# A six-stage transformer block on one core: work at the stage boundaries reordered, zeroing and first norms moved

### What is the reference?

```python
ln = _layernorm
x = x + window_attention(ln(x), w_qkv, w_out)                 # A: 16 heads of 64, window 32, rotated
x = x + cross_attention_top32(ln(x), ctx, ...)                # B: one head of 128, softmax over the 32 best of 154
x = x + fp4_gated_ffn(ln(x), w_gate, w_up, w_down)            # C: quantized in blocks of 16, inner width 352
x = x + performer(ln(x), ...)                                 # D: 6 layers, 16 heads of 8, causal linear attention, ffn 512
x = x + cross_attention(ln(x), ctx, ctx, ...)                 # E: 16 heads of 8, softmax over 154
x = x + local_transformer(ln(x), ...)                         # F: 6 layers: shifted tokens, l2-normed rotated window
                                                              #    attention (16 heads of 64), then layer norm and gelu ffn
```

### What was edited?

The diff reorders the lists of the engines around the boundaries; no arithmetic of the six stages is changed, but for the inverse of the softmax denominators in E, which ScalarE now makes as exp(-ln(v)) in place of VectorE's reciprocal.

- B: the transposes and values of the first tiles are issued before the second half's projections are done with, and the transposes of C's weights move into the middle of the tile loop (banks 0, 1, 5 instead of 0, 1, 2). The second half's output is added inside C's first quantization, and the second norm of C follows that quantization.
- D: the eight blocks `Vz` are zeroed by eight DMAs from a host-made array of zeros, 128 x 2176 float32 each (1114 KB), issued once A has ended. The layer's first weights are loaded once B has ended. The norm of `b` = 0 is begun inside C, that of `b` = 1 inside D's first half.
- E: the norm, projections and head-spread keys (`KB`) of `b` = 0 move into D's last half. Those of `b` = 1, and the output of `b` = 0, move between the steps of E. Its zeroing goes to GpSimd.
- F: its weights are loaded once D has ended, its zeroing goes to GpSimd, and the norm, shift and table scaling of `b` = 0 move into E; the output of E's `b` = 1 and the norm of F's `b` = 1 run inside F's first unit, by hooks in its head and projections.
- Areas of `big` and of `fix` are moved so that what is written early overlaps nothing in use.

The lists of ScalarE are reordered to match. The core of the diff:

```diff
@@ -919,20 +924,23 @@
             norm_pe(pe, "B1", 1, 7, x[:, cols(1)], (x_new.at(("A", 1)),))
-            b_qkv_pe(pe, 1)
-            b_score_pe(pe, 1)
-            c_w_pe(pe)
             for n in range(TILES + 1):
+                if n == TILES - 2:
+                    b_out_pe(pe, 0)
                 if n == TILES - 1:
                     norm_mean_pe(pe, "C1", 0, 4, x[:, cols(0)], (x_new.at(("B", 0)),))
                 if n < TILES:
                     b_turn_pe(pe, n)
+                if n == 0:
+                    b_qkv_pe(pe, 1)
+                    b_score_pe(pe, 1)
+                if n == TILES:
+                    norm_var_pe(pe, "C1", 0, 4)
                 if n > 0:
-                    if n == TILES:
-                        norm_var_pe(pe, "C1", 0, 4)
                     b_values_pe(pe, n - 1)
-                if n == TILES - 2:
-                    b_out_pe(pe, 0)
+                if n == NT:
+                    c_w_pe(pe)
+            c_xn_pe(pe, 0)
             b_out_pe(pe, 1)
...
@@ -1030,9 +1040,8 @@
             norm_sub_dve(dve, "C1", 0, 4, x[:, cols(0)])
+            norm_mul_dve(dve, "C1", 0)
             b_norm_dve(dve, 1)
-            norm_mul_dve(dve, "C1", 0)
-            out_dve(dve, "B", 1, Bb[:, 3:4], B_Y[1])

...
@@ -1145,12 +1158,15 @@
                     last.then_inc(*full[k].mark(("C", b, "h", t)))
+                if b == B - 1:
+                    norm_mean_pe(pe, "D0", 0, 4, x[:, cols(0)], (x_new.at(("C", 0)),))
                 pe.wait_ge(*turned4.at(("h", b, NT - 1)))
                 take(pe, 3)
                 for ch in range(3):
                     m = min(128, I0 - 128 * ch)
                     last = pe.matmul(ps[:, 3, :], dT[0:m, ch, :], hT[0:m, ch, :], start=ch == 0, stop=ch == 2)
                 last.then_inc(*full[3].mark(("C", b, "y")))
+            norm_var_pe(pe, "D0", 0, 5)

...
@@ -1220,20 +1238,30 @@
         def c_dve(dve):
-            norm_sub_dve(dve, "C1", 1, 7, x[:, cols(1)])
-            c_x_dve(dve, 0)
-            norm_mul_dve(dve, "C1", 1)
+            c_x_dve(dve, 0, lambda: out_dve(dve, "B", 1, Bb[:, 3:4], B_Y[1]))
+            norm_dve(dve, "C1", 1, 7, x[:, cols(1)])
             c_x_dve(dve, 1)
             c_h_dve(dve, 0)
             c_hq_dve(dve, 0)
             c_h_dve(dve, 1)
             c_hq_dve(dve, 1)
             c_out_dve(dve, 0)
+            norm_sub_dve(dve, "D0", 0, 4, x[:, cols(0)])
+            step(dve, dve_step, dve.memset(den_eps, 1e-6))
+            dve.wait_ge(d_const, 64)
+            d_om_dve(dve, 0)
             c_out_dve(dve, 1)
-
+            norm_mul_dve(dve, "D0", 0, o[:, cols(0)])
+            dve.wait_ge(*normed.at(("D0", 0)))
+            dve.sem_inc(o_ready, 1)
+
+
+        E_OUT = (3, 5)

         def e_max_pe(pe, b):
             for t in range(NT):
+                if (b, t) == (1, 1):
+                    e_y_pe(pe, 0)
                 for j in range(2):
...
@@ -1294,30 +1322,44 @@
-        def e_pe(pe, before):
+        def e_y_pe(pe, b):
+            out_pe(pe, "E", b, Ew[:, 3, :], aT, b_ctx.at(("E", b)), E_OUT[b])
+
+        def e_pe(pe):
             for b in range(B):
-                norm_pe(pe, "E1", b, b, x[:, cols(b)], wait=(x_new.at((before, b)),))
-            for b in range(B):
-                qkv_pe(pe, "E", b, Ew)
                 pe.wait_ge(*q_ready.at(("E", b)))
                 pe.wait_ge(*kb_ready.at(b))
                 e_max_pe(pe, b)
+                if b == 0:
+                    norm_mean_pe(pe, "E1", 1, 6, x[:, cols(1)], (x_new.at(("D", 1)),))
+                else:
+                    norm_mean_pe(pe, "F0", 0, 6, x[:, cols(0)], (x_new.at(("E", 0)),))
                 pe.wait_ge(*vv_ready.at(("E", b)))
                 e_score_pe(pe, b, 0)
+                if b == 0:
+                    norm_var_pe(pe, "E1", 1, 7)
+                else:
+                    norm_var_pe(pe, "F0", 0, 7)
                 for i in range(5):
                     if i < 4:
                         e_score_pe(pe, b, i + 1)
                     e_out_pe(pe, b, i)
-                out_pe(pe, "E", b, Ew[:, 3, :], aT, b_ctx.at(("E", b)))
+                if b == 0:
+                    qkv_pe(pe, "E", 1, Ew)
...
@@ -1328,35 +1370,67 @@
+                act.wait_ge(*full[7].at(("E", b, "o", 1)))
+                step(act, act_step, act.activation(rd, ps[:, 7, :], ACT.Ln))
+                act.sem_inc(free[7].mark()[0], 1)
+                act.activation(rd, rd, ACT.Exp, scale=-1.0).then_inc(*e_inv.mark(b))
+                if b == 0:
+                    qkv_act(act, "E", 1, Eb)
+                    e_bias_act(act, 0)
...
         def e_dve(dve):
-            dve.wait_ge(*x_new.at(("D", 1)))
-            step(dve, dve_step, dve.memset(mx, 0.0))
-            dve.memset(VE, 0.0)
-            dve.memset(VR, 0.0).then_inc(*vv_one.mark("zero"))
-            for b in range(B):
-                norm_dve(dve, "E1", b, b, x[:, cols(b)])
-            for b in range(B):
-                dve.wait_ge(*k_ready.at(("E", b)))
-                dve.tensor_tensor(KB, kt.unsqueeze(1).to_broadcast([128, 4, S]), hmask.unsqueeze(2).to_broadcast([128, 4, S]), ALU.mult)\
-                    .then_inc(*kb_ready.mark(b))
-                for t in range(NT):
-                    for j in range(2):
-                        dve.wait_ge(*full[4 * j + 3].at(("E", b, t, j)))
-                        dve.tensor_reduce(mx[:, t, :].rearrange("p (r i) -> p r i", r=4)[:, :, 2 * j:2 * j + 2],
-                                          ps[:, 4 * j:4 * j + 4, 0:2 * S].rearrange("p r (i k) -> p r i k", i=2), AX, ALU.max)\
-                            .then_inc(*e_max.mark((b, t, j)))
-                        dve.wait_ge(*e_max.at((b, t, j)))
-                        for r in range(4):
-                            dve.sem_inc(free[4 * j + r].mark()[0], 1)
-                dve.wait_ge(*full[7].at(("E", b, "o", 1)))
-                dve.reciprocal(rd, ps[:, 7, :]).then_inc(*e_inv.mark(b))
-                read(dve, 7, e_inv, b)
-                dve.tensor_tensor(aT, ps[:, 6, :], rd, ALU.mult).then_inc(*e_norm.mark(b))
-                read(dve, 6, e_norm, b)
-                out_dve(dve, "E", b, Eb[:, 3:4])
+            dve.wait_ge(*vv_one.at("zero"))
+            e_max_dve(dve, 0)
+            norm_dve(dve, "E1", 1, 6, x[:, cols(1)])
+            e_divide_dve(dve, 0)
+            e_kb_dve(dve, 1)
+            e_max_dve(dve, 1)
+            norm_sub_dve(dve, "F0", 0, 6, x[:, cols(0)])
+            aside_dve(dve, 0)
+            norm_mul_dve(dve, "F0", 0, x[:, cols(0)])
+            dve.wait_ge(*normed.at(("F0", 0)))
+            shift_dve(dve, 0, (moved, 1))
+            f_tab_dve(dve, 0)
+            e_divide_dve(dve, 1)
+
+        def e_pool(pool):
+            pool.wait_ge(*x_new.at(("D", 0)))
+            pool.memset(mx, 0.0)
+            pool.memset(VE, 0.0)
+            pool.memset(VR, 0.0).then_inc(*vv_one.mark("zero"))
+            pool.wait_ge(*x_new.at(("D", 1)))
+            step(pool, pool_step, pool.memset(xsh[64:128, :, 0:1], 0.0))
+            pool.memset(P, 0.0)
+            pool.memset(V2, 0.0).then_inc(*zeroed.mark("F"))
...
@@ -1571,25 +1650,55 @@
+        def d0_mean_pe(pe):
+            pe.wait_ge(*x_new.at(("C", 1)))
+            pe.matmul(ps[:, 4, :], mean_m[:, :], x[:, cols(1)], start=True, stop=True).then_inc(*full[4].mark(("D0", 1, "mean")))
+
+        def d0_var_pe(pe):
+            pe.wait_ge(*squared.at(("D0", 1)))
+            pe.matmul(ps[:, 5, :], mean_m[:, :], sq[:, 1, :], start=True, stop=True).then_inc(*full[5].mark(("D0", 1, "var")))
+
+        def d0_sq_act(act):
+            act.wait_ge(*centred.at(("D0", 1)))
+            act.activation(sq[:, 1, :], xc[:, 1, :], ACT.Square).then_inc(*squared.mark(("D0", 1)))
+
+        def d0_root_act(act):
+            act.wait_ge(*full[5].at(("D0", 1, "var")))
+            step(act, act_step, act.activation(rs[:, 1, :], ps[:, 5, :], ACT.Ln, bias=eps5[:, 0:1]))
+            act.activation(rs[:, 1, :], rs[:, 1, :], ACT.Exp, scale=-0.5).then_inc(*rooted.mark(("D0", 1)))
+
+        def d0_mul_dve(dve):
+            norm_mul_dve(dve, "D0", 1, o[:, cols(1)])
+            dve.wait_ge(*normed.at(("D0", 1)))
+            dve.sem_inc(o_ready, 1)
...
@@ -1785,25 +1905,39 @@

+        def d_sum_x_dve(dve, b):
+            o_wait(dve, LAYERS, b)
+            dve.tensor_tensor(x[:, cols(b)], x[:, cols(b)], o[:, cols(b)], ALU.add).then_inc(*x_new.mark(("D", b)))
+
         def d_dve_half(dve, h):
             hd, tl = head_of(h), tail_of(h)
             if tl:
                 d_a_dve(dve, *tl)
             if hd:
                 d_qk_dve(dve, *hd)
+            else:
+                for k in range(4):
+                    dve.sem_inc(free[k].mark()[0], 1)
+                d_sum_x_dve(dve, 0)
             if tl:
                 if tl[1] == 0:
                     d_bias_dve(dve, tl[0])
                 d_centre_dve(dve, "D1", *tl, 4, "wo", 0)
+            if not tl:
```

(110 more changed lines are left out.)

178 lines of the change are left out of this document (119 added, 59 removed).

### What did one profiled run look like?

The page is one execution under the profiler, slowest core; times in us unless marked ns, Lnnn a source line. Parts: engine busy times, 40 slices in busy tenths (PEclk is TensorE's granted clock), DMA queues, the critical chain, the costliest instruction groups (busy, mean ns, idle before and its releaser), DMA issues.

```text
span 1825.0 us, 37900 instructions
## 1 busy us (share of the span) xinstructions
PE 1598.0 (88%) x15445; PEld 865.5 (47%) x15445; DVE 1211.4 (66%) x2060; ACT 904.7 (50%) x1581; POOL 583.9 (32%) x546
## 2 busy tenths in 40 slices
PE   7877656999999998676899999999999999989996
PEld 2545324556556654221364454545546454453543
DVE  6685566556656564433777776877867787687773
ACT  2445322453444343223566566666666656656563
POOL 5461000000000000000556455465544646545461
PEclk9998567999999999677899999999999999999998
DMA  7130010000000000002313313142231422314120
GB/s 244 36 98 1 0 30 11 7 20 1 21 20 1 21 1 1 1 1 89 124 43 120 106 44 121 63 125 84 77 124 37 148 76 75 109 52 136 57 82 12
DMA packets 49514, 110.48 MB, mean 61 GB/s; under 512 B 15168, under 2 KB 20032, under 8 KB 48192
## 3 DMA queue, kind: packets, MB, share of 16 engines
q1 hardware_dynamic: 49344, 108.07, 18.2%
HBM read 28.61 MB, written 0.52 MB: 16 GB/s over the span
## 4 chain that ended last, share of the span: by engine, by line
PE 53%; DVE 27%; ACT 9%; issue 5%; DMA 2%; POOL 2%; SPq 1%; DVEq 0%; ACTq 0%
DVE nm L652 4%; PE ps L285 4%; PE ps L290 4%; DVE nm L638 3%; PE ps L1506 3%; PE ps L423 3%; PE ps L413 3%; PE ps L274 3%; PE ps L1557 3%; DVE big L655 2%; PE ps L1566 2%; PE ps L1525 2%; PE ps L396 2%; DMA big<-big 2%; DVE big L1750 2%
## 5 line engine op out<-in xcount | busy, mean ns | idle before, releaser
L699 POOL TENSOR_TENSOR big<-big 128x512 f32<-128x512 f32 x112 | 142.9, 1276 | 903.3 <-DMA big<-big 902.4
L708 POOL TENSOR_TENSOR big<-big,nm 128x384 f32<-128x384 f32 x224 | 189.4, 866 | 186.7 <-DVE nm L645 186.7
L603 DVE TENSOR_TENSOR big<-ps,big 128x512 f32<-128x512 f32 x224 | 153.7, 686 | 84.4 <-ACT sq L485 56.1
L538 ACT ACTIVATE big<-big 128x384 f32<-128x384 f32 x224 | 109.4, 522 | 126.1 <-DVE big L655 125.9
L604 DVE TENSOR_TENSOR big<-ps,big 128x512 f32<-128x512 f32 x224 | 152.6, 681 | 0.0
L413 PE MATMUL ps<-big 128*64 128x64 f32 x3584 | 129.1, 225 | 24.1 <-ACT big L550 23.8
L413 PEld LDWEIGHTS ps<-big 128*64 128x64 f32 x3584 | 115.1, 138 | 64.6 <-ACT big L550 47.5
L1750 DVE TENSOR_TENSOR big<-ps,fix 128x512 f32<-128x512 f32 x192 | 119.2, 683 | 36.4 <-PE ps L1506 36.0
L700 POOL TENSOR_TENSOR big<-big 128x512 f32<-128x512 f32 x112 | 143.1, 1277 | 0.0
L396 PE MATMUL ps<-ident,big 128*128 128x128 f32 x896 | 128.5, 282 | 14.5 <-POOL big L708 12.5
L692 POOL TENSOR_TENSOR big<-big 128x512 f32<-128x512 f32 x84 | 107.1, 1275 | 72.2 <-ACT big L530 72.1
(11 more groups left out here) (286 smaller groups left out, 2892.3 us busy)
## 6 DMA issues: line engine op xcount, KB each, us to landing
big<-big SPq DMA_DIRECT2D x224, 256.0 KB, 2.4
big<-big SPq DMA_DIRECT2D x112, 128.0 KB, 2.4
big<-in_F_w SPq DMA_DIRECT2D x6, 1536.0 KB, 6.7
big<-big SPq DMA_DIRECT2D x84, 64.0 KB, 2.0
big<-in_D_w SPq DMA_DIRECT2D x12, 256.0 KB, 2.9
big<-in_F_wo SPq DMA_DIRECT2D x6, 512.0 KB, 4.4
big<-in_F_w SPq DMA_DIRECT2D x6, 341.0 KB, 3.0
big<-in_A_w SPq DMA_DIRECT2D x1, 1536.0 KB, 11.1
```

The source lines that it names most:

```text
L603: dve.tensor_tensor(tmp[:, i, w, :], ps[:, k, :], tb[:, 2 * w, :], ALU.mult).then_inc(*part.mark((key, b, p, 0)))
L708: pool.tensor_tensor(v, v, nm[:, p % 3, 16 + 4 * h:20 + 4 * h].unsqueeze(2).to_broadcast([128, 4, KW]), ALU.mult)\
```

### How long did it take before?

| what | value |
|---|---|
| median time, runs | 1828.43 us (1827.32 to 1828.60) |
| profiled execution: own time, span | 1826.93 us, 1825.0 us |
| busy share of the span: PE, DVE, ACT, POOL | 88%, 66%, 50%, 32% |
| granted TensorE clock: whole span; 175 to 200; 250 to 275; 400 to 425; 750 to 775; 1100 to 1125 us | 0.938; 0.53; 0.70; 1.00; 0.59; 1.00 |
| idle of DVE in stage B, behind the first half's output | 4.87 us, then 5.26 us |
| end of stage C: last sum on DVE; then "issue" until the next instruction | 264.15 + 0.69 us; 3.81 us |
| Performer: last sum on DVE ends | 735.28 + 0.69 us |
| stage E, first half: last denominator ready | 791.48 us |
| stage F, memsets ahead of its norms (DVE) | 0.91, 2.19 and 3.47 us |
| issue to landing of F's 1536 KB of weights | 6.7 us |

### What was expected?

Serial chains of VectorE, TensorE and ScalarE were taken to bound the stage boundaries, five of which change. 8.5 + 21.5 + 13 + 4 + 25.5 = 72.5 us off 1828.4 gave 1756 us, range 1745 to 1772.

### What happened to the run time?

Faster: a run takes 4.0% less time than it did.

The changed kernel took 1753.26 us (median; 1752.27 to 1755.46), the kernel before 1827.88 us in the same runs: a ratio of 0.9596, 95% interval 0.9579 to 0.9612, or 74.6 us less. The forecast was 1756. The profiled execution has a span of 1751.1 us against 1825.0, 73.9 us less.

A forecast was written before the change was run, and what follows sets the result against it.

The forecast's parts named there:

- First cross attention: First cross attention: transposes begun earlier remove about 10 us of VectorE idling, next stage's second norm returns 1.5; 8.5 us less.
- The step that 10 us of idle time would go: First cross attention: VectorE's 4.87 and 5.26 us idle, placed behind the first half's output, go with earlier transposes.
- Into the Performer: Feed forward to Performer: zeroing, 3.81 us before it and norms leave the chain; 24.4 less 3 returned, taken as 21.5.
- The 3 us for the second norm inside the first half: Performer's first half: the second norm, moved inside it, returns 3 us of the 24.4 us gained.
- Into the second cross attention: Performer's last sum to first maximum: start moves from 752.70 to near 739, 13 us less.
- Between its halves: Second cross attention: reciprocal and serial projection shrink, 7 us less; norm matmuls between scores return 3; net 4.
- Into the rotated passes: Last denominator to first rope multiply: 28 us less by early preparation, 2.5 returned inside the unit; net 25.5.
- The rival of slow zeroing transfers: Performer's start: eight zeroing transfers ahead of its weights run far below 235 GB/s; time about 1836 us; slower given 0.02.
- the 80 us feared: Performer's start: slow zeroing transfers hold its first values 80 us longer than forecast.

### Why was the prediction right, and where its terms missed?

The prediction was 1756 us, 72.5 us less, from work that leaves the serial chain at five boundaries; measured were 1753.3 us, 74.6 less. The main cause is the one it named: zeroing, norms, copies and loads that stood in the chain between two stages no longer stand there. Three parts were put back one at a time. With the Performer's zeroing alone put back on VectorE, the way from the feed forward's first gate multiply to the Performer's first q eviction grew by 17.4 us (a 14.56 us memset and 3.81 us of issue time ahead of it), and the time by 15.4 us. With the Performer's two first norms alone put back, that way grew by 10.3 us and the span by 5.6. With the last boundary alone put back (memsets, norms, shifts, tables and weights ahead of the rotated passes), the span grew by 21.2 us. By the medians the three are worth 42.1 of the 74.6 us. The first cross attention and the two boundaries at and inside the second one were not put back; what they gave is read from one trace of each kernel. The other reading, that a denser TensorE got a higher clock and this made the gain, was tried at the Performer's start alone: 64 idle matmuls raised the granted clock there from 0.57 to 1.00 in the kernel before, and this brought 3.3 us of the 26.2 that the change took out between the feed forward's last sum and the end of the Performer's first half. Elsewhere the share of the clock is open. The long stretches inside the Performer and the rotated passes, at 0.99 in both kernels, did not get shorter. At the boundaries TensorE's busy time fell with the higher clock, by 8.3 us in the first cross attention, 2.3 in the second one's first half and 6.5 on the way into the rotated passes, and up to so much of these gains may be the clock's. The terms one by one, by the two traces:

- **First cross attention, 8.5 forecast, 6.2 measured.** The step that 10 us of idle time would go was too large. VectorE's two waits of 4.87 us (for the first half's inverse) and 5.26 us (for its output projection), both ahead of that output and not behind it, shrank to 3.17 and 1.74, not to nothing: the transposes of the feed forward's weights now stand right ahead of the first half's inverse on ScalarE, whose copies of them wait 2.05 us for TensorE. Besides, this stage's length depends on the granted clock: in six kernels with its changed order it took 64.9 to 68.9 us, with the clock in its middle at 0.81 in the trace of the changed kernel and at 0.50 in that of 68.9 us. So 6.2 is itself uncertain by some 4 us. At 0.50 in this window the stage took 72.0 us in the old order (the kernel before with idle matmuls added later on) and 68.1 and 68.9 us in the new one, so the order is worth 3 to 4 us at like clock, and the rest of the 6.2 may be the clock's.
- **Into the Performer, 24.4 less 3 forecast, 28.8 less 0.9 measured.** The forecast placed the first norm's variance, root and multiply behind the last sum, 6.8 us to the q eviction. In the trace the norm's multiply began 2.33 us after the last sum had started, and the q eviction began 4.67 us after that sum's start, against 7.5 forecast; and the sum itself came 1.6 us earlier. The 3 us for the second norm inside the first half are not settled: with both norms put back the half took 26.25 us at a granted clock of 0.98, with the norm inside it 29.17 at 0.90, and in the kernel before, without it, 28.26 at 0.91. So the norm costs between 0.9 us, at like clock, and 2.9.
- **Into the second cross attention, 13 forecast, 12.6 measured.** The maximum starts 0.61 us after the start of the Performer's last sum in place of 17.42; the Performer's stretch up to that sum grew by 4.2 us.
- **Between its halves, 4 forecast, 7.2 measured.** From the ready denominator to the next maximum 13.45 us became 5.02, 8.4 less in place of 7; the first half's maxima and scores, with the norm's matmuls between them, took 1.2 us more in place of 3. Of the 8.4 us, 2.0 are not a matter of order: the inverse of the denominators took 3.36 us as VectorE's reciprocal and 1.34 us as ScalarE's logarithm and exponential.
- **Into the rotated passes, 25.5 forecast, 22.4 measured.** The way from the ready denominator to the first rope multiply fell from 33.5 to 2.6 us, 30.9 less, more than forecast. But 4.1 us were returned in the second half's scores (a norm, and the first half's output between the maxima, after which the next maximum waited 1.67 us for TensorE), and 4.4 in the first unit instead of the 2.5. At an idle GpSimd the work moved into the unit would be some 0.74 + 0.43 + 0.68 + 0.42 + 0.42 = 2.7 us (an estimate from the durations in these traces), near the 2.5. In the first unit GpSimd works, and the three copies took 3.58 us in place of some 1.3. With them on ScalarE the unit's stretch fell from 36.41 to 32.72 us; remade as reductions on VectorE, they took 2.05 us and the stretch 34.62. Since the same stretch took 34.99 us in another kernel whose copies were as slow, the copies' own times are shown, and their share in the 4.4 only roughly. The span of the kernel with this boundary put back, 21.2 us more, is lower than its own stretches, which grew by 23.5.

Two terms were too small, by 6.4 and 3.2 us, and three too large, by 2.3, 0.4 and 3.1. They cancel to 3.8 us, and to 1.4 with the 1.2 us each by which the first stage and the rest of the rotated passes were longer in this trace. So the sum was better than its terms, and that is luck. (Two terms were also rounded on the way: from 752.70 to 739 it is 13.7 us and not 13, and 24.4 less 3 is 21.4.) The rival of slow zeroing transfers did not come: the eight of them ran in the first cross attention at 366 GB/s with a DMA share of 0.88 from 165 to 178 us, and the 80 us feared did not show. The stage took 64.97 to 68.88 us in the five traces with these transfers and 64.94 us in the one without (the memset back), so a cost of a few us is not excluded; in the trace of the changed kernel there is none.

### To carry to other kernels

A boundary between stages is worth costing as one chain, from the last result of one stage to the first instruction that sets the next stage's pace, and what hangs on it only because of where it stands in an engine's list (memsets, weights' loads, a second half's norm) can come off at nearly its full time: the memset gave 17.4 of 18.4 us. A norm whose hand-overs partly overlap other work gives less, here 10.3 us at its old place and 5.6 in the span. What is moved into a running stage must be priced in that stage: by the engine that sets its pace, and by what the neighbours do there. Cut both traces at the same instructions and compare the stretches; single executions of a lightly loaded stage differ by microseconds with the granted clock.

### What did the runs show of the hardware?

- A plain VectorE copy of 128x512 float32 from SBUF to SBUF took 0.43 us at an idle GpSimd and 1.44 us when a GpSimd tensor_tensor had begun 0.12 us earlier; the same transfer written as a reduction took 0.69 us beside the same instruction. Where a GpSimd instruction began under such a copy, it took 1.45 in place of 1.28 us. In the eight traces every token-shift copy over 0.5 us, 116 of 396, had begun while a GpSimd instruction ran. The Trainium skill, "SBUF — State Buffer", section "SBUF: two separate sides", has VectorE's two-port modes and GpSimd share a port pair as an exclusive lock that the later one waits for; the trace agrees.
- The same program can take longer when the work ahead of it ends at another moment: the kernel before with idle matmuls at the Performer's start was 5 us ahead at the first reduction of the rotated passes and 5.9 us behind at the end of the span, with 50 copies at 44.5 us in place of 26.1. Of the 50, 32 began under a GpSimd instruction and took over 0.5 us, in place of 11, and the waits for them before TensorE's weight loads came to 12.9 us in place of 2.6. Why so many more of them met GpSimd was not found.
- 3.81 us of "issue" time stood ahead of the large memset in all three traced kernels that have it (before, filled, memset back), and nowhere in the others at this place. The gap ahead of a memset grows with its size: 0.39, 0.60 and 0.92 us stood ahead of those of 1024, 2560 and 4096 elements per partition at the last boundary, 3.81 ahead of 17408. What it is stays open.
- The same code of the first cross attention was granted a clock of 0.81 or of 0.50 (all of it at the lower level, 1.2 GHz) between 170 and 185 us in two kernels that do not differ before the rotated passes. A pair of 128x512 matmuls of its projections took 1.92 us at the lower and 1.02 at the upper level. What decides between them was not tried.
